# Slot scalars by one turn and four small SyncE transfers per sequence, with the instruction lists laid out anew behind the third projection

## The chip, the cores and the metric

The kernel runs on the 8 cores of one Trainium2 chip. Each core computes 2 of the 16 sequences, with no exchange between cores. The metric is the device time of the slowest core in microseconds. A core has five engines that run instruction lists of their own and meet through semaphores: TensorE (PE in the profile), VectorE (DVE), ScalarE (ACT), GpSimd (POOL) and SyncE (SP), which here only issues transfers.

## The reference, cut to what matters

```python
# x: (16, 256, 128); D=128, H=2 heads of 64, M=128 features, FF=512; E=16 experts, EF=256, cap=32
q, k, v = (x @ Wq, x @ Wk, x @ Wv)            # per head; q and k scaled by 64**-0.25
qp, kp = phi(q, omega), phi(k, omega)         # exp(z - max z) / sqrt(M) + 1e-6, z = proj - |x|^2/2
num, den = causal linear attention            # sum over s' <= s of (qp . kp) v and of (qp . kp)
h = layernorm(x + (num / den) @ Wo, eps=1e6) * gamma + beta
x = layernorm(x + relu(h @ W1 + b1) @ W2 + b2)
logits = silu(x @ router_w1) @ router_w2      # (256 tokens, 16 experts)
probs = softmax over the tokens, per expert
w, idx = top_k(probs, 32)                     # each expert picks 32 of 256 tokens
w = w / (sum of w + 1e-9)
g = x[idx]                                    # gather, (16, 32, 128)
y = (silu(g @ w1[e]) * (g @ w2[e])) @ w3[e] * w
x = layernorm(x + scatter_add(idx, y))
```

## The kernel before

The two sequences of a core are `b` = 0 and 1, each with `T` = 2 blocks of 128 tokens (`t`). Every engine has a list of calls such as `relu(b, t, pair)`, written out by hand in one order at the end of its part of the code; the engine takes them strictly in that order, and each call waits on semaphores for what it reads. No planner works at run time: the order of these lists is what the diff changes.

The stages are: feature and value projections of `xT`; exponentials with the row maxima from DVE; transposes of the features; scores, mask, attention; the first norm (`sums`, `moments`, POOL's `inv_std`, `normalise`); feed-forward (`transpose_ffn`, `ffn_in`, `ffn_up`, `relu`, `ffn_down`, `ffn_out`); second norm, written `n` = 1, whose scale `rstd` enters the router through `router_silu`; router (`transpose_router`, `router_in`, `router_hidden`, `router_silu`, `transpose_silu`, `silu_in`, `router_logits`).

Then comes the choice of tokens. The logits of a sequence lie as 16 experts x 256 tokens. DVE finds the 32 largest of each row in four rounds of 8: `top` (MAX8), `take` (replaces them by a very small number) and `where` (their positions). POOL turns the positions of each round into floats (`as_float`) and writes them onto a diagonal (`index_row`), DVE does this for the last round (`last_index_row`), and PE's `spread` (line 950) multiplies by ones, so that each of 128 partitions has all 512 positions. `one_hot` compares with the token number, and `gather` multiplies x2 by it. x2 is kept as a high and a low part, by ACT's `high_part` and POOL's `low_part`. ACT's `row_sums` and `chosen_exps` give the softmax weights.

The 16 experts are worked off in four quads `q` of 4 experts x 32 slots = 128 rows: `gate_value`, `gate_silu`, `gated`, `transpose_hidden`, `hidden`, `expert_down`, `weighted` and `weighted_low`, and at the end `combine`, which multiplies by a 0/1 matrix `place` made by POOL, adding back x2. `keep_warm(b, n, count)` issues bf16 matmuls of constants into a bank whose result nobody reads.

`place` and `weighted` want for each slot, on its own partition, its token position and its weight: the tile `slot`, 128 partitions x 2 x 4 quads. Before, DVE transposes `idxf` (positions, experts x slots) and `wgt` (weights) apart as 32x32 blocks into `turned`. ACT then copies each by four small activations, one for each group of 32 partitions (`slots(b, n)`, line 426):

```python
by_quad = turned[b][:, n, 0:E].rearrange("c (q j) -> c j q", j=EQ)
for j in range(EQ):
    op = act.activation(slot[b][j * CAP:(j + 1) * CAP, n, :], by_quad[:, j, :], ACT.Copy)
```

POOL's `places(b, q)` waits for the first of these (`n` = 0, positions), and `weighted(b, 0)` for both. SyncE's queue is idle from the last weight load (issued at about 14 us) until the stores.

## Time and profile before

| | us |
|---|---|
| median of 3 runs | 64.9 (64.69 to 65.0) |
| the profiled execution: its own time | 65.14 |
| the profiled execution: span of its slowest core | 63.3 (all cores 62.3 to 63.3) |

| engine | busy us | share of the span | instructions |
|---|---|---|---|
| PE | 55.8 | 88% | 461 |
| DVE | 39.3 | 62% | 140 |
| ACT | 40.6 | 64% | 123 |
| POOL | 24.6 | 39% | 65 |

The span runs from the first to the last instruction of a core; the profiled execution's own time is 1.84 us longer, for what lies around it. PE's busy time includes the fillers of `keep_warm` (29 matmuls, line 825). In the chain of waits "issue" is a wait that the profile can't name. A row of an engine in order of time merges neighbours of the same line; a duration runs from start to result, so a following independent instruction may begin somewhat earlier.

### The profile page before, as it was taken

The page shows a single profiled execution, that of the slowest core. Times are in us where ns is not written, and L with a number is a line of the kernel's source. Part 1 is how long each engine was busy: PE and PEld are TensorE (multiplying, and loading weights), DVE is VectorE, ACT ScalarE, POOL GpSimd, SP SyncE. Part 2 cuts the span into 40 slices and gives each one's busy share as a digit, 9 for nine tenths or more (in the row PEclk, how much of TensorE's full clock was granted, in tenths as well). Part 3 has the DMA queues.
Part 4 walks back from the last instruction along what each step waited for, and adds up shares of the span by engine and source line. Part 5 has one row for each costly group of instructions (what it writes and reads, how often), then busy time and mean ns, then how long its engine had stood idle before and what let it go on. Part 6 is the DMA issues. An engine that isn't in the chain of part 4 may idle for free.

```text
span 63.3 us, 1378 instructions; the slowest of 8 cores (62.3 to 63.3 us)
## 1 busy us (share of the span) xinstructions
PE 55.8 (88%) x461; PEld 35.6 (56%) x461; DVE 39.3 (62%) x140; ACT 40.6 (64%) x123; POOL 24.6 (39%) x65
## 2 busy tenths in 40 slices
PE   4999889999999999999999879999998999997000
PEld 1335256789999997997543233317245536776000
DVE  0002433367998878385999899989154636458930
ACT  0632078899702998998448879499999998611000
POOL 6970000003330326233197449990000299602820
PEclk9999999999999999999999999999999999999955
DMA  0798943999999999998300000000000000000022
GB/s 0 201 156 173 271 127 84 270 285 375 417 339 246 295 295 310 305 321 339 124 21 0 0 10 5 0 0 0 0 0 0 10 0 0 0 0 10 0 83 83
DMA packets 3543, 8.16 MB, mean 129 GB/s; under 512 B 464, under 2 KB 2256, under 8 KB 3024
## 3 DMA queue, kind: packets, MB, share of 16 engines
q1 hardware_dynamic: 3104, 7.48, 38.6%
q10 hardware_dynamic: 432, 0.59, 3.5%
q8 instruction: 4, 0.07, 0.4%
q14 instruction: 3, 0.02, 0.1%
HBM read 7.81 MB, written 0.26 MB: 127 GB/s over the span
## 4 chain that ended last, share of the span: by engine, by line
PE 55%; ACT 13%; DVE 12%; DMA 10%; issue 2%; SPq 1%; POOL 1%; POOLq 1%; ACTq 0%
DMA xT<-in_xT 10%; PE bank L975 8%; PE bank L996 7%; PE bank L896 5%; PE bank L858 4%; PE bank L887 4%; PE bank L984 4%; PE bank L911 4%; ACT reluT L376 3%; PE bank L878 3%; PE bank L1013 3%; PE bank L869 3%; DVE idx L631 3%; PE bank L959 3%; PE bank L825 2%; PE bank L921 2%
## 5 line engine op out<-in xcount | busy, mean ns | idle before, releaser
L258 POOL TENSOR_TENSOR rstd<-mv,minus_half 128x1 f32<-128x1 f32 x12 | 6.6, 558 | 15.5 <-DVE mv L596 15.5
L289 POOL TENSOR_SCALAR place<-iota,slot 128x256 fp32r<-128x256 f32 x8 | 7.3, 916 | 7.7 <-ACT slot L426 7.7
L825 PE MATMUL bank<-const-bfloat16-1.0 128*128 128x512 bf16 x29 | 9.3, 449 | 0.8 <-PEq L1170 0.8
L975 PE MATMUL bank<-wgv,xg 128*32 128x512 f32 x64 | 8.1, 600 | 0.5 <-ACT xg L431 0.5
L354 ACT ACTIVATE feat<-bank,negmax 128x128 f32<-128x128 f32 x16 | 4.6, 374 | 2.0 <-DVE negmax L550 2.0
L550 DVE TENSOR_REDUCE negmax<-bank 128x4 f32<-128x512 f32 x4 | 2.8, 692 | 4.6 <-PE bank L858 4.6
L825 PEld LDWEIGHTS bank<-const-bfloat16-1.0 128*128 128x128 bf16 x29 | 2.8, 111 | 4.9 <-issue 4.0
L250 POOL TENSOR_TENSOR resid<-x_tok,b2r 128x256 f32<-128x256 f32 x2 | 1.5, 727 | 9.8 <-DMA b2r<-in_b 9.8
L681 DVE SCALAR_TENSOR_TENSOR yehl<-bank,slot,yehl 128x128 fp32r<-128x128 f32 x8 | 2.8, 350 | 3.6 <-ACT yehl L447 3.6
L996 PE MATMUL bank<-wdn,hT 128*32 128x128 f32 x128 | 4.9, 277 | 0.0
L376 ACT ACTIVATE reluT<-bank,cols 128x128 f32<-128x128 f32 x16 | 4.6, 371 | 0.3 <-PE bank L911 0.3
L858 PE MATMUL bank<-wfeat,xT 128*128 128x512 f32 x8 | 4.3, 615 | 0.5 <-DMA xT<-in_xT 0.5
L921 PE MATMUL bank<-wf,reluT 128*128 128x128 f32 x32 | 4.6, 277 | 0.0
L676 DVE TENSOR_TENSOR hm<-sg,bank 128x256 f32<-128x256 f32 x8 | 3.3, 417 | 2.0 <-ACT sg L436 2.0
L996 PEld LDWEIGHTS bank<-wdn,hT 128*32 128x32 f32 x128 | 3.2, 109 | 2.2 <-ACT hT L440 1.2
L911 PE MATMUL bank<-zT,wf 128*128 128x128 f32 x32 | 4.4, 275 | 0.0
L447 ACT ACTIVATE yehl<-bank,slot 128x128 fp32r<-128x128 f32 x8 | 3.0, 370 | 2.2 <-PE bank L996 2.1
L921 PEld LDWEIGHTS bank<-wf,reluT 128*128 128x128 f32 x32 | 4.2, 195 | 0.1
L911 PEld LDWEIGHTS bank<-zT,wf 128*128 128x128 f32 x32 | 4.0, 192 | 0.0
L540 DVE TENSOR_SCALAR wfeat<-bank 128x256 f32<-128x256 f32 x1 | 0.4, 425 | 5.6 <-PE bank L832 5.6
L369 ACT ACTIVATE zT<-bank,cols 128x128 f32<-128x128 f32 x4 | 1.9, 465 | 3.0 <-PE bank L902 3.0
L436 ACT ACTIVATE sg<-bank 128x256 f32<-128x256 f32 x8 | 3.1, 390 | 0.7 <-PE bank L975 0.6
(112 smaller groups left out, 127.5 us busy)
## 6 DMA issues: line engine op xcount, KB each, us to landing
wgv<-in_wgv SPq DMA_DIRECT2D x4, 1024.0 KB, 15.7
wdn<-in_wdn SPq DMA_DIRECT2D x4, 512.0 KB, 15.2
xT<-in_xT SPq DMA_DIRECT2D x2, 128.0 KB, 4.7
wf<-in_W ACTq DMA_DIRECT2D x1, 256.0 KB, 6.4
x_tok<-in_x SPq DMA_DIRECT2D x2, 128.0 KB, 6.8
wf<-in_wf SPq DMA_DIRECT2D x1, 256.0 KB, 6.4
out<-outs SPq DMA_DIRECT2D x2, 128.0 KB, 2.1
w_qk<-in_w_qk ACTq DMA_DIRECT2D x1, 192.0 KB, 3.3
```

Source lines behind the costliest of these rows:

```text
L258: pool.tensor_tensor(rstd[n][b][:, t:t + 1], mv[n][b][:, t, 1:2], minus_half[:, t:t + 1], ALU.pow).then_inc(s_rstd[b][t], 1)
L289: pool.tensor_scalar(place[b][:, q, :], iota[:], slot[b][:, 0, q:q + 1], None, ALU.is_equal).then_inc(s_place[b], 1)
L354: op = act.activation(feat[b][:, t, f, :], ps(b, 2 * t)[:, f * M:(f + 1) * M], ACT.Exp, bias=negmax[b][:, t, f:f + 1])
L376: op = act.activation(reluT[b][:, t, c, :], ps(b, 2 * t + 1 - pair)[:, n * P:(n + 1) * P], ACT.Relu, bias=cols[:, 2 + c:3 + c])
L676: dve.tensor_tensor(hm[b][:, q, :], sg[b][:, q, :], ps(b, q % 2)[:, EF:2 * EF], ALU.mult).then_inc(s_hm[b], 1)
L825: pe.matmul(ps(b, n), warm[:, 0:P], warm, start=True, stop=True)
L858: pe.matmul(ps(b, 2 * t), xT[:, b, t * P:(t + 1) * P], wfeat[:].rearrange("p f m -> p (f m)"), start=True, stop=True).then_inc(s_proj[b], 1)
L896: op = pe.matmul(ps(b, 2 * t + 1)[:, h * w:(h + 1) * w], score[t][b][:, h, n, :], vs[b][:, n, h, :], start=(n == 0), stop=(n == t))
L911: op = pe.matmul(ps(b, 2 * t + 1 - pair)[:, n * P:(n + 1) * P], wf1[:, c * P:(c + 1) * P], zT[b][:, t], start=True, stop=True)
L921: op = pe.matmul(ps(b, 2 * t + 1)[:, 0:D], reluT[b][:, t, c, :], wf2[:, c, :], start=(c == 0), stop=(c == FC - 1))
L975: op = pe.matmul(ps(b, q % 2)[j * CAP:(j + 1) * CAP, :], xg[b][:, e * CAP:(e + 1) * CAP], wgv[:, e].rearrange("p n f -> p (n f)"), start=T ...
L996: op = pe.matmul(ps(b, 3)[j * CAP:(j + 1) * CAP, 0:D], hT[b][:, q, c, j * CAP:(j + 1) * CAP], wdn[:, q * EQ + j, c, :], start=(c == 0), st ...
```

## The change

Three things change.

1. The slots. The positions as floats and the weights now lie in one tile `picked` (32 x 2 x 32), DVE transposes it by one instruction (`turn(b)`), and SyncE moves the result by four transfers of 32 partitions x 2 x 4 floats (1 KB) per sequence. All 16 small copies leave ACT. Both `places` and `weighted` now wait for all four transfers, and hence positions too wait for the weights.
2. For a quad's four values to lie together in `turned`, the router's last columns come permuted from the host, and `idx_row` is written in that order. The number of elements is the same.
3. The lists of PE, ACT, DVE and POOL are in another order, from behind the third projection on. Eight fillers are left out: the late ones are now 1, 1, 1, 2, 2, 3 and 1 in place of 3, 3, 2, 5, 4 and 2.

```diff
@@ SyncE @@
+            def slots(b):
+                sp.wait_ge(s_turn[b], 1)
+                for j in range(EQ):
+                    sp.dma_start(slot[b][j * CAP:(j + 1) * CAP], turned[b][:, :, j * Q:(j + 1) * Q]).then_inc(s_slot[b], 16)
+            slots(0)
+            slots(1)
@@ GpSimd @@
-                pool.memset(idxf[b][:], 0.0).then_inc(s_set, 1)
-                pool.memset(wgt[b][:], 0.0).then_inc(s_set, 1)
+                pool.memset(picked[b][:], 0.0).then_inc(s_set, 1)
-                pool.wait_ge(s_slot[b], 1)
+                pool.wait_ge(s_slot[b], 16 * EQ)
+            residual(1)
             inv_std(0, 0, 1)
             inv_std(0, 1, 1)
-            residual(1)
...
@@ ScalarE @@
-            def slots(b, n):
-                act.wait_ge(s_turn[b], n + 1)
-                by_quad = turned[b][:, n, 0:E].rearrange("c (q j) -> c j q", j=EQ)
-                for j in range(EQ):
-                    op = act.activation(slot[b][j * CAP:(j + 1) * CAP, n, :], by_quad[:, j, :], ACT.Copy)
-                op.then_inc(s_slot[b], 1)
                 if q == 0:
-                    act.wait_ge(s_slot[b], 2)
+                    act.wait_ge(s_slot[b], 16 * EQ)
...
@@ VectorE @@
-            def turn(b, n):
-                src = (idxf, wgt)[n]
-                if n == 0:
-                    dve.wait_ge(s_idxf[b], ROUNDS)
-                    dve.wait_ge(s_set, 3 + T + 3 * B)
-                else:
-                    dve.wait_ge(s_wgt[b], 3)
-                dve.transpose(turned[b][:, n, :], src[b][:]).then_inc(s_turn[b], 1)
+            def turn(b):
+                dve.wait_ge(s_idxf[b], ROUNDS)
+                dve.wait_ge(s_wgt[b], 3)
+                dve.transpose(turned[b][:].rearrange("c n e -> c (n e)"), picked[b][:].rearrange("e n c -> e (n c)")).then_inc(s_turn[b], 1)
             feature_weights(1)
+            value_weights()
             maxima(0, 0)
-            value_weights()
             maxima(1, 0)
+            constants()
...
@@ TensorE @@
             router_logits(1, 1)
-            keep_warm(0, 1, 5)
             spread(0)
-            keep_warm(0, 3, 4)
+            keep_warm(0, 3, 3)
             gather(0, 0)
             gate_value(0, 0)
-            keep_warm(0, 3, 2)
+            keep_warm(0, 3, 1)
             gather(0, 1)
...
```

Three places show how the lists changed. In the rows a name ends in the number of its sequence (`reluT1` belongs to sequence 1), and a line number is that of the kernel it is from.

ACT behind the feed-forward of sequence 0, before. `zT` is `ffn_in`, `y2T` is `router_in`, `rsilu` is `router_silu`, `rsiluT` is `silu_in`:

```order
L376 ACTIVATE reluT0<-bank,cols 128x128 x4
L387 ACTIVATE y2T0<-bank 128x128
L369 ACTIVATE zT1<-bank,cols 128x128
L393 ACT_TABLE_LOAD
L393 ACTIVATE rsilu0<-bank,rstd1_0 128x128
L387 ACTIVATE y2T0<-bank 128x128
L376 ACTIVATE reluT1<-bank,cols 128x128 x4
L393 ACTIVATE rsilu0<-bank,rstd1_0 128x128
L398 ACTIVATE rsiluT0<-bank 128x128
L387 ACTIVATE y2T1<-bank 128x128
L398 ACTIVATE rsiluT0<-bank 128x128
```

And now:

```order
L384 ACTIVATE reluT0<-bank,cols 128x128 x4
L395 ACTIVATE y2T0<-bank 128x128
L401 ACT_TABLE_LOAD
L401 ACTIVATE rsilu0<-bank,rstd1_0 128x128
L395 ACTIVATE y2T0<-bank 128x128
L377 ACTIVATE zT1<-bank,cols 128x128
L401 ACTIVATE rsilu0<-bank,rstd1_0 128x128
L406 ACTIVATE rsiluT0<-bank 128x128
L395 ACTIVATE y2T1<-bank 128x128
L406 ACTIVATE rsiluT0<-bank 128x128
L384 ACTIVATE reluT1<-bank,cols 128x128 x4
```

`zT1` moved behind the table load and `router_in(0, 1)`, and the four `relu` of sequence 1 moved behind both silus of sequence 0 and three copies of the router.

PE at the same place, before. `zhat` feeds `transpose_ffn`, `y2` feeds `transpose_router`, `reluT` feeds `ffn_down`, `y2T` feeds `router_hidden`:

```order
L911 MATMUL bank<-zT0,wf1 128x128 x4
L927 MATMUL bank<-ident,y20 128x128
L902 MATMUL bank<-ident,zhat1 128x128
L921 MATMUL bank<-wf2,reluT1 128x128 x2
L921 MATMUL bank<-wf2,reluT0 128x128 x4
L911 MATMUL bank<-zT1,wf1 128x128 x2
L933 MATMUL bank<-rwc,y2T0 128x128
L927 MATMUL bank<-ident,y20 128x128
```

And now:

```order
L900 MATMUL bank<-zT0,wf1 128x128 x4
L916 MATMUL bank<-ident,y20 128x128
L910 MATMUL bank<-wf2,reluT1 128x128 x2
L910 MATMUL bank<-wf2,reluT0 128x128 x4
L922 MATMUL bank<-rwc,y2T0 128x128
L891 MATMUL bank<-ident,zhat1 128x128
L916 MATMUL bank<-ident,y20 128x128
L910 MATMUL bank<-wf2,reluT1 128x128 x2
```

`transpose_ffn(1, 1)` (`zhat1`) stands behind `router_hidden(0, 0)` (`y2T0`), no longer ahead of six matmuls of `ffn_down`.

DVE at the start of the top-k of sequence 0, before. `MAX`, `MATCH_REPLACE` and `MAX_INDEX` are `top`, `take` and `where`; `y21` is `ffn_out(1, 1)`, followed by its `sums` and `moments`:

```order
L608 TENSOR_TENSOR y21<-bank,resid1 128x128
L590 BN_STATS stats<-y21 128x6
L620 MAX val0<-bank 16x8
L626 MATCH_REPLACE left1_0<-val0,bank 16x256
L596 BN_AGGR mv1_1<-stats 128x2
L620 MAX val0<-left1_0 16x8
L631 MAX_INDEX idx0<-val0,bank 16x8
L626 MATCH_REPLACE left0_0<-val0,left1_0 16x256
L631 MAX_INDEX idx0<-val0,left1_0 16x8
L620 MAX val0<-left0_0 16x8
L626 MATCH_REPLACE left1_0<-val0,left0_0 16x256
L631 MAX_INDEX idx0<-val0,left0_0 16x8
```

And now:

```order
L615 MAX val0<-bank 16x8
L621 MATCH_REPLACE left1_0<-val0,bank 16x256
L626 MAX_INDEX idx0<-val0,bank 16x8
L615 MAX val0<-left1_0 16x8
L626 MAX_INDEX idx0<-val0,left1_0 16x8
L603 TENSOR_TENSOR y21<-bank,resid1 128x128
L621 MATCH_REPLACE left0_0<-val0,left1_0 16x256
L585 BN_STATS stats<-y21 128x6
L615 MAX val0<-left0_0 16x8
L591 BN_AGGR mv1_1<-stats 128x2
L621 MATCH_REPLACE left1_0<-val0,left0_0 16x256
L626 MAX_INDEX idx0<-val0,left0_0 16x8
```

The top-k of sequence 0 begins ahead of `ffn_out(1, 1)` and takes this and the `sums` of the same block in between.

## Rows read from the trace of the kernel before

**Rows 1.** Busy time by stretch: engine busy us (x instructions), then PEclk, DMA share, GB/s
```profile
30.00:35.50 5.50, 5.31 (x28) 2.18 (x26) 5.33 (x23) 3.58 (x12) 3.43 (x11) 1.00 0.12 48
35.50:44.00 8.50, 7.98 (x64) 3.42 (x64) 8.01 (x31) 6.93 (x22) 5.55 (x12) 1.00 0.01 3
48.00:55.00 7.00, 6.95 (x124) 4.14 (x125) 3.41 (x11) 6.34 (x25) 4.52 (x5) 1.00 0.01 2
58.10:63.30 5.20, 0.11 (x1) 0.00 (x0) 2.60 (x10) 0.00 (x0) 2.18 (x4) 0.70 0.17 50
```

**Rows 2.** Chain of waits: start us, us, what
```profile
35.84 0.97 PE bank L825 x4
...
46.71 0.20 ACT slot L426
```

**Rows 3.** PE in order of time: start us, us, engine, line, operation, [idle before]
```profile
24.32 0.27 PE L927 MATMUL bank<-ident,y 128*128 128x128 f32 x1
...
24.69 0.33 PE L902 MATMUL bank<-ident,zhat 128*128 128x128 f32 x1
...
24.86 1.50 PE L921 MATMUL bank<-wf,reluT 128*128 128x128 f32 x12
...
29.71 0.61 PE L942 MATMUL bank<-rsiluT,rw 128*16 128x128 f32 x4
```

**Rows 4.** ACT in order of time, 25 to 29 us
```profile
25.77 1.28 ACT L393 ACT_TABLE_LOAD   x1
...
27.49 1.21 ACT L376 ACTIVATE reluT<-bank,cols 128x128 f32<-128x128 f32 x4
...
28.59 0.37 ACT L393 ACTIVATE rsilu<-bank,rstd 128x128 f32<-128x128 f32 x1
```

**Rows 5.** DVE in order of time, 23 to 36 us
```profile
23.89 0.74 DVE L601 TENSOR_SCALAR zhat<-y,mv,rstd 128x128 f32<-128x128 f32 x1
...
29.82 0.29 DVE L608 TENSOR_TENSOR y<-bank,resid 128x128 f32<-128x128 f32 x1
...
30.36 0.42 DVE L620 MAX8 val<-bank 16x8 f32<-16x256 f32 x1
...
35.05 0.28 DVE L637 TENSOR_TENSOR idx_row<-idx,ident 16x128 bf16<-16x128 uint32 x1
```

**Rows 6.** POOL in order of time, 23 to 28 us
```profile
23.82 0.73 POOL L250 TENSOR_TENSOR resid<-x_tok,b2r 128x256 f32<-128x256 f32 x1
...
27.32 0.55 POOL L258 TENSOR_TENSOR rstd<-mv,minus_half 128x1 f32<-128x1 f32 x1 [1.63 <-DVE mv L596]
```

**Rows 7.** PE in order of time, the two spread matmuls
```profile
35.47 0.37 PE L950 MATMUL bank<-idx_row,ones_bf 16*128 16x512 bf16 x1 [0.16 <-DVE idx_row L637]
...
42.38 0.37 PE L950 MATMUL bank<-idx_row,ones_bf 16*128 16x512 bf16 x1
```

**Rows 8.** ACT in order of time, 33 to 51 us
```profile
33.77 1.28 ACT L412 ACT_TABLE_LOAD   x1
...
37.47 0.38 ACT L431 ACTIVATE xg<-bank 128x256 f32<-128x256 f32 x1 [0.36 <-PE bank L959]
...
49.40 1.73 ACT L426 ACTIVATE slot<-turned 32x4 f32<-32x4 f32 x8
```

**Rows 9.** SyncE's queue in order of time, then DMA issues (KB each, median us to landing)
```profile
1.24 0.43 SPq L199 DMA_DIRECT2D cols<-in_cols  x1
...
out<-outs SPq DMA_DIRECT2D x2, 128.0 KB, 2.1
...
cols<-in_cols SPq DMA_DIRECT2D x1, 3.0 KB, 3.0
```

**Rows 10.** POOL in order of time, the place masks
```profile
50.34 4.52 POOL L289 TENSOR_SCALAR place<-iota,slot 128x256 fp32r<-128x256 f32 x5 [7.66 <-ACT slot L426]
```

**Rows 11.** DVE in order of time, a transpose
```profile
43.65 0.20 DVE L672 STREAM_TRANSPOSE turned<-wgt 32x32 f32<-32x32 f32 x1
```

**Rows 12.** PE in order of time, the first fillers
```profile
0.83 3.57 PE L825 MATMUL bank<-const-bfloat16-1.0 128*128 128x512 bf16 x8 [0.83 <-PEq L1170]
```

More of the change, by code:

```diff
@@ L492, in _ @@
             row_sums(0)
-            slots(0, 0)
             chosen_exps(0)
             gathered(0, 0)
+            high_part(1, 0)
+            gate_silu(0, 0)
             high_part(1, 1)
-            gate_silu(0, 0)
             gathered(0, 1)
             gate_silu(0, 1)
+            row_sums(1)
             hidden(0, 0)
-            row_sums(1)
             chosen_exps(1)
-            hidden(0, 1)
             gathered(1, 0)
             gate_silu(0, 2)
-            slots(0, 1)
+            gate_silu(0, 3)
             gate_silu(1, 0)
@@ L509, in _ @@
             gate_silu(1, 1)
+            hidden(0, 1)
             gathered(1, 1)
-            gate_silu(0, 3)
             hidden(0, 2)
@@ L514, in _ @@
             weighted(0, 1)
[L515 to L516 removed]
+            hidden(0, 3)
+            hidden(1, 1)
             weighted(1, 0)
+            weighted(0, 2)
             gate_silu(1, 2)
[L519 to L521 removed]
+            weighted(1, 1)
+            weighted(0, 3)
             gate_silu(1, 3)
[L523 removed]
             hidden(1, 2)
[L525 removed]
             weighted(1, 2)
@@ L739, in _ @@
             normalise(1, 1, 0)
-            ffn_out(1, 1)
-            sums(1, 1, 1)
+            normalise(1, 0, 1)
             top(0, 0)
             take(0, 0)
-            moments(1, 1, 1)
-            top(0, 1)
-            where(0, 0)
-            take(0, 1)
-            where(0, 1)
-            top(0, 2)
+            where(0, 0)
+            top(0, 1)
+            where(0, 1)
+            ffn_out(1, 1)
+            take(0, 1)
+            sums(1, 1, 1)
+            top(0, 2)
+            moments(1, 1, 1)
             take(0, 2)
@@ L754, in _ @@
             last_index_row(0)
+            normalise(1, 1, 1)
             top(1, 0)
-            turn(0, 0)
             one_hot(0, 0)
+            take(1, 0)
             where(1, 0)
-            take(1, 0)
-            normalise(1, 1, 1)
             top(1, 1)
@@ L1047, in _ @@
             ffn_up(1, 0, 0)
+            ffn_up(1, 0, 1)
+            transpose_ffn(0, 1)
             ffn_down(0, 0, 0)
-            transpose_ffn(0, 1)
-            ffn_up(1, 0, 1)
             ffn_down(0, 0, 1)
```

163 lines of the change are left out of this document (78 added, 85 removed).

## The prediction

> **What bounds the kernel now.** I read the busy shares by stretch first, then the chain of waits, then each engine in order of time around the places where the lists change. The stretches [rows 1] show three regimes. From 30.0 to 35.5 TensorE (PE) is busy 5.31 of 5.50 us, but partly with fillers (L825), while VectorE (DVE) is busy 5.33 of 5.50: this is the serial top-k of sequence 0. From 35.5 to 44.0 DVE is still full (8.01 of 8.50). From 48 to 55 PE is busy 6.95 of 7.00 us with real work and ScalarE (ACT) 6.34. From 58.1 to the end nothing runs on PE; 5.2 us of last norm and store remain, and the change leaves that part its operations. So time can be won (a) by starting the top-k of sequence 0 earlier, (b) by shortening what stands between it and the packed stretch, and (c) only a little inside the packed stretch, where just 0.05 us of PE's idle time is left from 48 to 55. The copies into `slot` do lie on the chain [rows 2], yet PE had other work beside most of them.
>
> **Part 1, up to 24 us.** PE, ACT and DVE exchange neighbours, with the same operations. `value_weights` now precedes `maxima(0, 0)` on DVE. A 128x128 piece costs DVE 0.29 [rows 5], so this one of twice the size delays the first exponentials by 0.3 to 0.6 us. Their reader, `transpose_features(0, 0)`, stands behind four more projections on PE, so I charge nothing, and 0.3 as the worst. `residual(1)` on GpSimd (POOL) moves from beside `normalise(0, 1, 1)` to beside `normalise(0, 1, 0)`. Before, that normalise took 0.74 us while `residual(1)` ran from 23.82 for 0.73 [rows 5, 6]. The two ended together, which looks like one waiting for the other. The wait is thus moved, not removed: its old victim was on the way of PE, its new one has some slack. I take -0.1 for this part, between -0.3 and +0.3.
> The Trainium skill ("SBUF — State Buffer", section on the two separate sides) says that VectorE and GpSimd share a port pair held exclusively for a whole instruction. The row agrees in size: 0.74 beside 0.73. By the rule the new place would cost its victim up to 0.4 us, inside the bound above.
>
> **Part 2, sequence 0's router ahead of sequence 1's feed-forward.** On PE `transpose_ffn(1, 1)` stood in front of the six matmuls of `ffn_down(1,0,0)`, `(0,1,0)` and `(0,1,1)`. It began at 24.69, 0.37 after the transpose before it, where one takes 0.11 in a row, and the matmuls at 24.86 [rows 3]: 0.26 of waiting and 0.17 for itself. It now follows `router_hidden(0, 0)`. With part 1 that brings `ffn_out(0, 1)` and all that hangs on it forward by 0.5 to 0.7. On ACT the table load at 25.77, which has only `rstd` to wait for, stood behind the `zT` of sequence 1 [rows 4]. It should start near 25.25 and end near 26.55. Then `rsilu0` of block 1 (28.59) had four `relu` of sequence 1 ahead of it, 1.21 us from 27.49 [rows 4]. These leave. What holds it now is the later of two: `rstd` of that block, read at 27.32 plus 0.55 = 27.87 on POOL [rows 6], which moves 0.45 forward with `ffn_out(0, 1)`, giving 27.42; and `router_hidden(0, 1)` on PE near 27.50. So it starts near 27.55, 1.05 earlier. Next, before, `ffn_down(1, 1, 1)` (0.45 of issue) ran between the transpose of `rsilu` and the logits, which began at 29.71 and let MAX8 start at 30.36, after an add and a statistics pass of sequence 1 (0.29 each) [rows 3, 5]. Now: 27.55 + 0.37 activation + 0.33 transpose + 0.28 copy + 0.39 logits + 4 hand-overs of 0.04 = 29.08 (the pieces by their like: 0.37 and 0.61 for four matmuls in [rows 3, 4], 0.27 for a transpose without a wait ahead, a plain copy somewhat under a scaled one). MAX8 of `val0` starts 1.3 earlier. Bounds: -1.5 and -0.8 (if `ffn_in(1, 1)`, 0.35 on ACT, or a hand-over lands badly).
> The top-k itself becomes longer. From 30.36 to the end of `idx_row` at 35.33 [rows 5] it took 4.97 us. Two operations of sequence 1 move into it, an add and a statistics pass, about 0.21 of issue each: +0.42. `where(0, 0)` no longer follows `top(0, 1)`, which gains nothing. Thus the last index row of sequence 0 stands at 29.07 + 5.41 = 34.48, 0.85 earlier.
>
> **Part 3, sequence 1's logits: what is late next.** `spread(0)` (L950, 35.47 [rows 7]) stands on PE behind `router_logits(1, 1)`, and `top(1, 0)` on DVE ahead of `one_hot(0, 0)`. Both need sequence 1's last logits. Their path now starts at `moments(1, 1, 1)` inside the top-k, about 3.3 us after its start (32.4). Then 0.20 itself, 0.55 rstd on POOL [rows 6], the same 0.37, 0.33, 0.28 and 0.39 as above and 5 hand-overs of 0.04 give 34.7. `spread(0)` comes at 34.48 + 0.14 = 34.62, so this ties: 0.1 is lost at worst if all goes by these rows, and each tenth more on this path is a tenth of the gain. `spread(0)` -0.85, and after it three fillers (0.24 each [rows 2]) instead of four, which end before `hot0` is there.
> ACT loads the exponential table at 33.77 before [rows 8]. Now `row_sums(0)` follows `silu_in(1, 1)`, which ends near 34.2, so the load runs from 34.3 to 35.6, and 0.37 + 0.18 of sums, 0.3 of `chosen_exps` and hand-overs make ACT free at 36.4. `xg0` came at 37.47 [rows 8] and is due at 36.45: ready just in time, because the four slot copies that stood between (0.21 each, with a wait) are gone. `gate_value(0, 0)` then begins at 36.87 for 37.91, -1.0. One filler instead of two follows it (-0.24).
> DVE, full in this stretch [rows 1], sets `spread(1)`, 42.38 before [rows 7]. In it the `turn` (0.18) leaves and `normalise(1, 1, 1)` (0.25) moves ahead of `one_hot(0, 0)`. Summing its list from 35.07 gives the last row of sequence 1 at 41.06 and `spread(1)` at 41.2, -1.15.
>
> **Part 4, the slots.** Removed: 16 copies on ACT of 0.21 (eight took 1.73 [rows 8]), 3.4 us, and two of four transposes (0.20 [rows 11]). The one of 32x64 is not in the trace; between 0.20 and 0.40, I take 0.25. Added: four transfers of 1 KB each on SyncE's queue. A transfer of 3 KB cost 0.43 of queue and landed 3.0 after its issue, in the crowded start; the 128 KB store landed 2.1 after its issue, on idle queues [rows 9]. Less the 0.5 of issue in it that is 1.6 to 2.6 after the last issue. I take 1.6, since the queues are idle at 42 too. `turn(0)` ends near 41.8: +0.05 + 4 x 0.47 + 1.6 = 45.35, upper bound 46.4. Its first reader that matters is `weighted(0, 0)` on ACT. Behind two table loads of 1.28, `gathered(1, 0)` and three silus, ACT comes to it at 45.7. So the landing is covered by 0.35. If it is late, `gate_silu(1, 1)`, `hidden(0, 1)` and `gathered(1, 1)` are queued behind it, and PE waits for `hidden(0, 1)`: up to 0.7. `slot1`: SyncE free at 43.75, landing 47.2, needed at 48.9. On POOL the eight `place` need 0.90 each (five took 4.52 [rows 10]). From 45.4, with a wait for `slot1`, they end by 52.7. The last of sequence 0 is needed near 54, the last of sequence 1 near 56: covered by 1.3.
> The Trainium skill ("DMA: Bandwidth & Descriptors", rules for kernel authors) tells one to coalesce many small transfers, and gives about 2.0 us fixed for one in its anatomy section. By that figure, an estimate, `slot0` would land at 45.8, 0.05 behind ACT: nothing to speak of. The 2.1 of the store agrees.
>
> **Part 5, the packed stretch.** By the same bookkeeping `gate_value(1, 1)` ends near 45.6, and the stretch to the last combine has the same work as before; ACT's relief leaves fewer waits. The shift at `gate_value(1, 3)` (51.4 before) is -1.15 and could grow to -1.4 at the end. Since small waits that I can't see only add, I take -1.1 at the end of the combine, and the same for the end, as the last 5.2 us stay.
> Sum for the profiled execution: span 63.3 - 1.1 = 62.2, time 65.14 - 1.1 = 64.0. The median of the runs shown is 64.9, 0.24 below the profiled time, so 63.8.
>
> **Rivals.**
> A, the gain dies between the top-k and `spread(0)`. The path of part 3 has no slack: were `moments(1, 1, 1)` or its rstd on POOL (which first does `low_part(0, 0)`, behind ACT) late by 0.8, logits, `spread(0)`, `one_hot(0, 0)` and ACT's table load shift with it. Then only the filler and slot savings remain, 0.2: 64.7. For it: a tie of three queues. Against it: PE has 0.5 of idle time there in my count.
> B, the slots land late, as the 3 KB row has it: 46.4 to 46.6 in place of 45.7. ACT and then PE lose 0.7, so 64.9 - 0.4 = 64.5. For it: that row. Against it: the row's crowded queues.
> C, slower: the granted clock falls. Before, it stands at 1.00 in all stretches with work and falls, to a mean of 0.70 in [rows 1], only once PE had stopped at 58.1. The lists drop eight of nineteen late fillers, and by my count PE is busy about 6.1 of 8.1 us from 29 to 37, where it was busy 97% before. If that is enough to bring the lower level (1.2 GHz for 2.4), a 512-column filler takes 0.45 (eight took 3.57 at the very start [rows 12]) instead of 0.24, and gather and gate matmuls with it: for the four gate and gather groups from 35.8 to 41, 3.2 us of PE on the path, +1.5 to +3, against -1.1: 65.3 to 66.8, I say 65.9. It decides as soon as more than 1.1 us of the path's matmuls run at the lower level. Against it: no pause of PE above 0.6 in my count. The Trainium skill's "TensorE: Matmul & The Clock Gate" names these two levels and ties them to how busy PE has been; the trace shows the fall only after PE's work ended.
> That the change doesn't do what it says is excluded for the slots; the router's columns are reordered in the input, so each quad's four values lie together.
>
> **How the numbers follow.** Forecast (gain 0.7 to 1.7, so 63.2 to 64.2): 0.46. A: 0.22. B: 0.16. C: 0.16. About 0.3 us (0.5%) is what a measurement of this kernel can tell from no change. Faster holds the forecast, most of B (0.14) and a little of A (0.05): 0.65. Same: 0.18, nearly all of A. Slower: C and a mishap of part 1, 0.17. The range reaches from 63.0 (the gain of 1.4 at the end of the combine, and a little) to 65.3, where C begins; some 0.05 lies below and 0.14 above.
>
> **What would show it.** Right: `MAX8 val0` first at 29.0 to 29.5; `idx_row` of DVE ending by 34.7; `spread(0)` within 0.2 of it; `xg0` near 36.5; `yehl0` first waiting for PE or nothing, not for a transfer; PE above 97% busy from 48 on; the clock at 1.00 to the end of PE's work. Wrong: ACT idle before `yehl0` until a landing (B); L950 waiting for logits and DVE idle ahead of `MAX8 val1` (A); fillers of 0.45 and a granted clock under 1.00 between 33 and 45 (C); a start of `ffn_up` later than before (part 1).

## The result, and the profile of the changed kernel

The changed kernel took 64.82 us, median of 20 runs (63.72 to 69.59), beside 65.13 us for the kernel before, median of 20 runs on the same chip (64.69 to 66.43). Some executions of either were disturbed at the clock; the ratio leaves them out, and so shows a larger gain than the two medians. It is 0.9855, 95% interval 0.9819 to 0.9891, a gain of 0.94 us where 1.1 was forecast. The same kernel in a later session gave 0.9917 (0.9859 to 0.9975), a gain of 0.54 us. Both intervals lie on the faster side, and the gain is somewhere between 0.25% and 1.8%.

The profiled execution took 64.48 us and its slowest core spanned 62.6 (62.2 forecast). From the changed kernel's page, its head, the busy times and PE's granted clock in 40 slices:

```profile
span 62.6 us, 1348 instructions; the slowest of 8 cores (61.1 to 62.6 us)
PE 54.0 (86%) x452; PEld 34.6 (55%) x453; DVE 39.2 (63%) x138; ACT 37.7 (60%) x107; POOL 24.6 (39%) x63
...
PEclk9999999999999999999999999999999999999998
```

The same stretches as in [rows 1], for core 6 of the changed kernel, with the packed stretch unchanged in place:

```profile
30.00:35.50 5.50, 5.17 (x29) 2.79 (x30) 5.36 (x23) 2.88 (x11) 3.20 (x9) 1.00 0.00 0
...
48.00:55.00 7.00, 7.00 (x128) 4.56 (x127) 2.52 (x8) 4.57 (x14) 6.29 (x8) 1.00 0.02 3
```

ACT fell from 6.34 to 4.57 us between 48 and 55 (the eight copies of sequence 1, 1.73 us in [rows 8], are gone), the granted clock stayed at 1.00, and PE has no idle time left there, where 0.05 us was before. Spans of whole cores compare badly, though. The feature projections of sequence 1 can't start before its `xT` has landed, and they started between 7.0 and 8.7 us on the eight cores of this one execution. Core 6 is the slowest only because it started last. On PE, with the idle time ahead in brackets:

```profile
8.71 1.10 PE L847 MATMUL bank<-wfeat,xT 128*128 128x512 f32 x2 [1.61 <-DMA xT<-in_xT]
```

So I cut each core's time from there (this pair of `wfeat,xT` matmuls, the "start" in what follows) at five events: the first `ffn_up`, the first MAX8 of sequence 0, `spread(0)`, `spread(1)` and the end of the last combine. These lengths agree within 0.03 us on all cores of an execution unless a range is given (of "maxima first" and "part 2 back" one core each has 15.67 and 15.68 in the last stage), so a change of 0.1 us is visible in them where whole runs differ by 1 us.

| kernel | start to ffn_up | to MAX8 | to spread(0) | to spread(1) | to the end of combine | sum |
|---|---|---|---|---|---|---|
| before | 12.37 | 9.88 | 5.11 | 6.91 | 15.82 | 50.09 |
| changed | 12.23-12.60 | 9.01 | 5.65 | 6.46 | 15.59 | 48.94-49.31 |
| slots alone | 12.38 | 9.87 | 5.11 | 6.88 | 17.05-17.64 | 51.3-51.9 |
| slots alone, turn(1) early | 12.35-12.98 | 9.87 | 5.11 | 6.88 | 16.09 | 50.3-51.0 |
| lists alone | 12.2-12.8 | 9.00 | 5.55 | 7.10 | 17.70 | 51.6-52.2 |
| lists alone, copies spread | 12.2-12.6 | 9.00 | 5.55 | 6.85 | 17.28 | 50.9-51.3 |
| maxima first | 12.24 | 9.01 | 5.65 | 6.46 | 15.59 | 49.0 |
| residual(1) back | 12.23-12.60 | 9.10 | 5.66 | 6.46 | 15.59 | 49.0-49.4 |
| part 2 back | 12.2-12.6 | 9.91 | 5.66 | 6.46 | 15.59 | 49.9-50.2 |
| nineteen fillers | 12.2-12.6 | 9.01 | 6.86 | 6.67 | 15.50 | 50.3-50.7 |
| no late fillers | 12.2-12.6 | 9.00 | 5.66 | 7.66-9.31 | 15.50 | 50.4-52.1 |
| low part earlier | 12.25 | 9.00 | 5.55 | 6.48 | 15.59 | 48.9 |
| one filler less | 12.25 | 9.02 | 5.55 | 6.48 | 15.59, three cores 15.8-16.6 | 48.9-49.9 |

The start of PE's top-k part and the two spreads on core 6, which answer to [rows 7], [rows 5] and [rows 8], in order of time (PE, DVE, ACT apart):

```profile
35.19 0.39 PE L931 MATMUL bank<-rsiluT,rw 128*16 128x128 f32 x2
35.61 0.37 PE L938 MATMUL bank<-idx_row,ones_bf 16*128 16x512 bf16 x1
...
42.07 0.39 PE L938 MATMUL bank<-idx_row,ones_bf 16*128 16x512 bf16 x1
```

```profile
29.96 0.42 DVE L615 MAX8 val<-bank 16x8 f32<-16x256 f32 x1
...
35.05 0.42 DVE L632 TENSOR_TENSOR idx_row<-idx,ident 16x128 bf16<-16x128 uint32 x1
```

```profile
37.61 0.38 ACT L430 ACTIVATE xg<-bank 128x256 f32<-128x256 f32 x1 [0.22 <-PE bank L947]
```

The last logits (L931) begin at 35.19 and DVE's index row ends at 35.47, both right ahead of `spread(0)` at 35.61: the tie that part 3 counted on is there. The index row is the later one. `spread(0)` stands 0.14 behind its end, as before (35.33 to 35.47), while PE could have taken it 0.32 behind the start of the logits, as it does in the kernel with the low part earlier (35.91 to 36.23), that is at 35.51.

### The profile page after: what moved, and what is told of

Read it like the earlier page. It is cut to its first block, busy times and chain, and to the rows that moved or that the text cites. A ratio compares the mean times of both kernels' runs of the same rounds, so it can differ in the third digit from the quotient of the medians.

```text
span 62.6 us, 1348 instructions; the slowest of 8 cores (61.1 to 62.6 us)
## 1 busy us (share of the span) xinstructions
PE 54.0 (86%) x452; PEld 34.6 (55%) x453; DVE 39.2 (63%) x138; ACT 37.7 (60%) x107; POOL 24.6 (39%) x63
## 4 chain that ended last, share of the span: by engine, by line
PE 48%; DVE 23%; DMA 11%; ACT 6%; issue 3%; POOL 2%; SPq 1%; POOLq 1%
PE bank L963 12%; DMA xT<-in_xT 11%; PE bank L984 7%; PE bank L972 5%; PE bank L847 4%; PE bank L947 4%; DVE y L577 3%; PE bank L1001 3%; DVE idx L626 3%; DVE val L615 2%; PE bank L858 2%; DVE left L621 2%; DVE stats L585 2%; ACT L401 2%; DVE score L553 2%
## 5 line engine op out<-in xcount | busy, mean ns | idle before, releaser
L814 PE MATMUL bank<-const-bfloat16-1.0 128*128 128x512 bf16 x20 | 7.3, 479 | 0.8 <-PEq L1162 0.8
L814 PEld LDWEIGHTS bank<-const-bfloat16-1.0 128*128 128x128 bf16 x21 | 2.2, 119 | 4.0 <-issue 3.7
L279 POOL CAST picked<-idx 16x8 f32<-16x8 uint32 x8 | 1.6, 194 | 5.8 <-DVE idx L626 5.7
```

The source lines that it names most:

```text
L814: pe.matmul(ps(b, n), warm[:, 0:P], warm, start=True, stop=True)
```

## The experiments

Each kernel is the changed one or the one before with the edit shown. Ratios are to the kernel before on the same chip.

### The two halves of the change, each alone

**Slots alone**: the new transfers with the old lists. The masks of sequence 0 move behind the index rows of sequence 1 on POOL, since they now wait for weights too.

```diff
  # lists of before, mechanism of after
- slots(0, 0) slots(0, 1) slots(1, 0) slots(1, 1)     (ACT)
- turn(b, 0) ... turn(b, 1)                           (DVE)
+ turn(b) in the place of turn(b, 1)                  (DVE)
+ places(0, 0..2) directly ahead of places(1, 0)      (POOL)
```

> The slots go by one turn and four SyncE transfers, but all lists keep the order of the kernel before (three of POOL's place masks had to move behind index_row(1, *), since they now wait for the weights; fillers as before). Theory (the gain of 0.9 us comes from the lists ahead of spread(0), the slots are worth at most 0.3): from MAX8 of sequence 0 to spread(0) 5.1 us as before, from spread(1) to the end of the last combine 15.6 to 15.9 (before 15.8), time within 0.3 us of before. Rival (ACT's relief of 16 copies, 3.4 us, carries the gain): spread(1) to the end at 15.0 or less, time 0.6 to 1.0 us below before. Third: POOL's masks, all late now, end after PE wants them: time above before by up to 1 us.

Measured 67.01 us, ratio 1.0241 (1.0179 to 1.0303): slower by 1.6 us, where no change within 0.3 was expected. The chain of waits on core 0 of this kernel, from 45 us on:

```profile
45.46 0.39 ACT sg L435
...
45.88 0.42 DVE hm L667
...
46.73 0.24 DVE turned L663
...
48.26 0.60 SPq L215
...
48.90 3.40 DMA slot<-turned
...
52.38 0.37 ACT yehl L446
```

In the old list `turn(1)` stands behind `gated(0, 2)`, which waits for a silu on ACT until 45.85. The transpose runs at 46.73, the transfers follow, the last lands at 52.3, and ACT's `weighted(1, 0)`, with all that is queued behind it, waits for 3.08 us. PE is busy 5.61 of 7.00 us from 48 to 55. The lateness has two parts: the transpose comes late, and the last transfer, which then meets an instruction fetch (below), took 2.93 to 3.50 us to land on the eight cores, in place of some 1.8. There is another wait, for sequence 0: ACT stood 1.19 us until the slots of `weighted(0, 0)` had landed at 47.23. POOL's masks, the third cause named ahead, were not what PE waited for: on core 0 the last mask of sequence 0 ended at 56.00 and its matmuls ran from 56.94.

**The same with the turn early**, the only edit being on DVE:

```diff
- gated(0, 2)
  weights(1, 1) weights(1, 2) turn(1)
+ gated(0, 2)
```

> Slots only, as in e1_slots_only, with one swap on DVE: the last two weights steps and turn(1) of sequence 1 ahead of gated(0, 2), whose silu comes only after a table load. In e1 the turn came at 46.7 on core 0 and the last transfer landed at 52.3, and ACT's yehl of sequence 1 with PE behind it waited for it. Theory (the place of turn(1) in DVE's list, not the transfers as such, costs e1 its 1.7 us): turn(1) near 44.9, last landing 49.0 to 50.0, spread(1) to the end back at 15.6 to 16.0 from 17.5, time within 0.4 us of before. Rival (transfers on the path are slow wherever they stand): a landing after 51 and 16.8 or more.

Measured 65.64 us, ratio 1.0077 (1.0005 to 1.0149). The last stage shrank from 17.05-17.64 to 16.09: the place of one transpose cost 1.0 to 1.6 us. At its new place the last transfer also lands sooner after its issue, in 1.75 to 2.78 us, so part of this is the fetch that it no longer meets so badly. Still ACT waits for a landing, here on core 0:

```profile
47.51 0.37 ACT L446 ACTIVATE yehl<-bank,slot 128x128 fp32r<-128x128 f32 x1 [1.19 <-DMA slot<-turned]
```

This is `weighted(0, 0)`, and the wait is the same 1.19 as in the kernel above: the transpose of sequence 0 ends at 43.60, the last of its transfers lands at 47.42, and ACT was free at 46.32. So in the two forms tried the transfers are no gain with the old lists. Once `turn(1)` is early enough, `turn(0)` is what DVE comes to too late.

**Lists alone**: the new order with ACT's copies. In this first form all eight copies of sequence 1 stand ahead of `weighted(1, 0)`.

```diff
+ slots(0, 0) ahead of chosen_exps(0), slots(0, 1) ahead of gate_silu(1, 0)    (ACT)
+ slots(1, 0), slots(1, 1) ahead of weighted(1, 0)                             (ACT)
+ turn(b, 0) and turn(b, 1) for turn(b)                                        (DVE)
+ last_as_float(0) behind index_row(0, 2)                                      (POOL)
```

> The changed lists and fillers, but the slots by ACT's 16 copies and four turns as before (last_as_float(0) on POOL one place earlier, so that the first turn can run). Theory: the way to MAX8 and to spread(0) is that of the changed kernel (MAX8 9.0 us after the first ffn_up, spread(0) 5.65 after MAX8), and the tail from spread(1) is 0.2 to 0.5 longer than its 15.6 because the copies are back on ACT; time 0.4 to 0.9 us below before. Rival (slots carry it): time within 0.3 of before or above.

Measured 67.00 us, ratio 1.0253 (1.0185 to 1.032), where a gain of 0.4 to 0.9 was expected. The stages up to `spread(0)` have the whole gain of the new lists; the last one gives it back. ACT and PE of this kernel, core 1, in order of time:

```profile
50.50 1.74 ACT L426 ACTIVATE slot<-turned 32x4 f32<-32x4 f32 x8
52.33 0.63 ACT L447 ACTIVATE yehl<-bank,slot 128x128 fp32r<-128x128 f32 x2
...
53.19 1.08 PE L996 MATMUL bank<-wdn,hT 128*32 128x128 f32 x32 [1.14 <-issue]
```

The 1.74 us of copies delay `weighted(1, 0)`, and PE then stands idle for 1.14 us, from 52.05.

**Lists alone with the copies spread** tests whether only my placing was bad:

```diff
  # against the kernel above
- slots(0, 0) ahead of chosen_exps(0);     slots(1, 0) ahead of weighted(1, 0)
+ slots(0, 0) behind gathered(0, 1);       slots(1, 0) behind gathered(1, 1)
- slots(0, 1) ahead of gate_silu(1, 0)
+ slots(0, 1) ahead of weighted(0, 0)
```

> Lists only, as in e2_lists_only, but ACT's copies spread out to where ACT idles or where their readers are near: slots(0, 0) behind gathered(0, 1), slots(0, 1) ahead of weighted(0, 0), slots(1, 0) behind gathered(1, 1), slots(1, 1) ahead of weighted(1, 0). Theory (with the sequence-1 work moved, ACT has no free 0.86 us left where the copies can go, so the new lists need the copies gone): xg0 0.7 earlier than in e2, spread(1) to the end 16.2 to 17.4, time 0.2 to 1.2 us above the changed kernel. Rival (only my places in e2 were bad): time within 0.3 of the changed kernel, spread(1) to the end 15.6 to 15.9.

Measured 66.47 us, ratio 1.0214 (0.9956 to 1.0471), an interval that by itself allows no change; the stages are clearer. The last one is 17.28 for 17.70, and 6.85 for 7.10 between the spreads. Better than the first form and still 1.7 us behind the changed kernel in the last stage. Within the two placings tried, the new lists need the copies gone, and by the two kernels before them the transfers need the new lists. Neither half was a gain by itself in any form tried.

### Part 1

**Maxima first**: the swap on DVE taken back.

```diff
- value_weights()
  maxima(0, 0)
+ value_weights()
```

> The changed kernel with one pair swapped on DVE: maxima(0, 0) ahead of value_weights again. Theory (the copy of 0.42 us ahead of the first maxima delays ACT's first exponentials and all behind them, and on cores whose inputs land early PE idles 0.15 to 0.35 for it): from project(1, 0) to the first ffn_up 12.2 to 12.3 on all cores instead of 12.23 to 12.60, time 0.1 to 0.3 us below the changed kernel, ratio to before 0.981 to 0.985. Rival (the spread over the cores comes from the router weights' or other landings): 12.2 to 12.6 stays, no change of time.

Measured 64.38 us, ratio 0.9839 (0.9764 to 0.9914). The first stage is 12.22 to 12.26 on all eight cores, where the changed kernel has 12.23 to 12.60, with everything behind it unchanged. `value_weights` ahead of the first maxima costs up to 0.37 us, on five of the eight cores of the first profiled execution (and on seven of the second, below). This swap lies ahead of the third projection, so the new order begins a little earlier than the list of changes says. DVE and ACT on core 1 of the changed kernel, then on core 1 here (their starts are 7.75 and 7.84):

```profile
7.87 0.42 DVE L541 COPY wvo<-bank 128x256 f32<-128x256 f32 x1 [1.81 <-PE bank L830]
8.21 1.40 DVE L545 TENSOR_REDUCE negmax<-bank 128x4 f32<-128x512 f32 x2
...
8.93 1.14 ACT L362 ACTIVATE feat<-bank,negmax 128x128 f32<-128x128 f32 x4 [2.96 <-DVE negmax L545]
...
11.46 0.67 ACT L369 ACTIVATE featT<-bank 128x512 f32<-128x512 f32 x1
```

```profile
7.53 0.69 DVE L545 TENSOR_REDUCE negmax<-bank 128x4 f32<-128x512 f32 x1 [1.47 <-PE bank L847]
...
8.25 1.14 ACT L362 ACTIVATE feat<-bank,negmax 128x128 f32<-128x128 f32 x4 [2.29 <-DVE negmax L545]
...
11.16 0.61 ACT L369 ACTIVATE featT<-bank 128x512 f32<-128x512 f32 x1
```

The first maxima start at 8.21 in place of 7.53, behind the `wvo` copy, the first exponentials 0.68 later, and ACT's copy of the transposed features still 0.30 later. The kernels can't be told apart by the whole time: in the profiled execution of the changed kernel the two cores that started last, 3 and 6, paid nothing. Core 4, which started early, paid nothing either; what decides which cores pay isn't shown.

**Residual back**: `residual(1)` on POOL behind `inv_std(0, 1, 1)` again.

```diff
- residual(1)
  inv_std(0, 0, 1)
  inv_std(0, 1, 1)
+ residual(1)
```

> The changed kernel with POOL's residual(1) back behind inv_std(0, 1, 1). Theory (residual(1) and a normalise on DVE exclude each other): normalise(0, 1, 0) falls from 0.67 to 0.34 us and the way from project(1, 0) to the first ffn_up shrinks by up to 0.1, or stays if that wait was covered; a normalise near 24 us takes 0.7 instead of 0.34, MAX8 up to 0.3 later after ffn_up. Rival (the 0.67 has another cause): both durations stay.

Measured 64.54 us, ratio 0.9843 (0.9729 to 0.9957). `normalise` on DVE, first in this kernel (core 4), then in the changed one (core 6):

```profile
19.59 0.34 DVE L596 TENSOR_SCALAR zhat<-y,mv,rstd 128x128 f32<-128x128 f32 x1
...
24.23 0.69 DVE L596 TENSOR_SCALAR zhat<-y,mv,rstd 128x128 f32<-128x128 f32 x1
```

```profile
19.62 0.67 DVE L596 TENSOR_SCALAR zhat<-y,mv,rstd 128x128 f32<-128x128 f32 x1
...
24.44 0.34 DVE L596 TENSOR_SCALAR zhat<-y,mv,rstd 128x128 f32<-128x128 f32 x1
```

Whichever stands beside `residual(1)` takes twice its time. At the old place this costs 0.09 us of the second stage (9.10 for 9.01), at the new one nothing.

### Part 2 and the top-k

**Part 2 back**: close to the old order of ACT and PE between `relu` and the router's logits, with DVE's list left new.

```diff
- relu(1, 1, 0) relu(1, 1, 1) behind the silus of sequence 0     (ACT)
+ relu(1, 1, 0) relu(1, 1, 1) ahead of router_silu(0, 1)
+ ffn_in(1, 1) ahead of router_silu(0, 0)
+ transpose_ffn(1, 1) ahead of ffn_down(1, 0, 0)                 (PE)
+ ffn_up(1, 1, 0) ffn_up(1, 1, 1) ahead of router_hidden(0, 1)
```

> The changed kernel with part 2 of the prediction undone on PE and ACT: transpose_ffn(1, 1) again ahead of the six ffn_down matmuls, ffn_in(1, 1) ahead of router_silu(0, 0), both ffn_up(1, 1, *) ahead of router_hidden(0, 1) and the four relu of sequence 1 ahead of router_silu(0, 1). Theory (this reordering is what brings MAX8 forward): from the first ffn_up to MAX8 9.5 to 9.9 us instead of 9.0 (before 9.88), and the time 0.4 to 0.9 us above the changed kernel. Rival (DVE's order does it: the top-k ahead of ffn_out(1, 1)): 9.0 to 9.3.

Measured 65.16 us, ratio 1.001 (0.9967 to 1.0053). The second stage is back at 9.91, with all other stages as in the changed kernel. So these moves are worth 0.9 us, and without them no gain is left. The rival named ahead, that DVE's new order brings MAX8 forward, is out: that order is still in this kernel. The four moves weren't tried one by one. By whole times the step is less sharp: the changed kernel beside it had 0.9859 to 0.9975, which just overlaps.

**Low part earlier**: POOL's `low_part(0, 1)` ahead of `index_row(0, 2)` (and ACT's `high_part(0, 1)` ahead of `router_silu(1, 1)`, which it needs), on top of maxima first.

> A version meant to be faster: the changed kernel with maxima(0, 0) ahead of value_weights, high_part(0, 1) ahead of router_silu(1, 1) on ACT, where ACT waits 0.76 for rstd, and low_part(0, 1) ahead of index_row(0, 2) on POOL. Theory (POOL's low_part beside DVE's last index row stretched that row from 0.28 to 0.42): the row takes 0.28 to 0.32, MAX8 to spread(0) 5.52 to 5.60 instead of 5.65, and project(1, 0) to ffn_up 12.24 on all cores; ratio to before 0.978 to 0.985. Rival (logits of sequence 1 stand as late as the row): 5.63 to 5.66 stays.

Measured 64.82 us, ratio 0.9857 (0.9748 to 0.9966), a little short of the 0.978 to 0.985 expected. DVE's last index row here (core 6), with the start of this core 0.7 us later than in the changed kernel:

```profile
35.77 0.28 DVE L632 TENSOR_TENSOR idx_row<-idx,ident 16x128 bf16<-16x128 uint32 x1
```

It takes 0.28 again, as in [rows 5], where the changed kernel has 0.42 beside POOL's

```profile
34.88 0.44 POOL L272 TENSOR_TENSOR x2hl<-x,x2hl 128x128 fp32r<-128x128 f32 x1
```

The stage is 5.55 for 5.65: 0.10 of the 0.14, as now the logits are the later of the two. The sum is 48.9 on every core, where the changed kernel has 48.94 at best. In whole times it can't be told from the changed kernel.

### The fillers

**Nineteen fillers**: the new lists with the late fillers of before (3, 3, 2, 5, 4, 2).

> The changed kernel with the nineteen late fillers of before at the corresponding places. Theory (of the eight removed, only those between silu transposes and logits of sequence 1 and the five ahead of spread(0) stand on a path that now ties): MAX8 to spread(0) 0.5 to 1.3 longer than 5.65, time 0.5 to 1.5 us above the changed kernel. Rival (fillers fit into PE's waits as before): MAX8 to spread(0) 5.65 to 5.8 and time unchanged within 0.3.

Measured 66.48 us, ratio 1.028 (1.0073 to 1.0487), 1.2 us more between MAX8 and `spread(0)` and 0.2 more from there to `spread(1)`. PE of this kernel, core 7:

```profile
35.30 0.39 PE L931 MATMUL bank<-rsiluT,rw 128*16 128x128 f32 x2
35.63 1.26 PE L814 MATMUL bank<-const-bfloat16-1.0 128*128 128x512 bf16 x5
36.82 0.38 PE L938 MATMUL bank<-idx_row,ones_bf 16*128 16x512 bf16 x1
```

Before, the last logits came early enough for five fillers to end ahead of `spread(0)`. In the new lists logits and index row tie, and the same five fillers stand on the path with their full 1.2 us.

**No late fillers**: all eleven that the changed kernel keeps are dropped.

> The changed kernel without any of its eleven late fillers. Theory (the clock is kept by the real matmuls, the fillers stand off the path): granted clock 1.00 until PE's work ends, MAX8 to spread(0) still 5.65, spread(0) to spread(1) within 0.1 of 6.46, time within 0.3 us of the changed kernel. Rival (the clock rival of the prediction, in its strongest form): the granted clock falls under 1.00 between 33 and 45 us, a gather of four matmuls takes 1.2 us instead of 0.6 and the time is 1 to 3 us above.

Measured 67.02 us, ratio 1.0316 (1.0113 to 1.0519). Here the expectation (the clock stays) was wrong: the granted clock fell to the lower level on every core, and in all four executions the mean clock of each core is 0.92 to 0.957, where the two profiled ones of the changed kernel have 0.97 to 1.00. Core 4, by stretch, then its PE rows:

```profile
34.00:36.00 2.00, 1.09 (x4) 0.34 (x4) 1.91 (x7) 1.76 (x5) 0.84 (x3) 0.93 0.00 0
36.00:38.00 2.00, 1.22 (x4) 0.93 (x4) 2.00 (x7) 1.28 (x7) 0.60 (x3) 0.50 0.00 0
38.00:40.00 2.00, 1.86 (x8) 0.20 (x8) 1.70 (x8) 1.57 (x3) 1.17 (x4) 0.50 0.03 8
40.00:42.00 2.00, 2.00 (x12) 1.13 (x12) 1.44 (x7) 0.96 (x3) 0.94 (x3) 0.50 0.00 0
42.00:45.00 3.00, 3.00 (x27) 0.77 (x19) 1.86 (x7) 2.01 (x4) 0.41 (x2) 0.91 0.00 0
...
36.44 1.22 PE L947 MATMUL bank<-hot,x2hl 128*128 128x256 f32 x4 [0.85 <-DVE hot L643]
38.14 1.93 PE L963 MATMUL bank<-wgv,xg 128*32 128x512 f32 x8 [0.47 <-ACT xg L430]
```

A gather takes 1.22 in place of 0.74 and the gate matmuls 1.93 in place of 1.07. From `spread(0)` to `spread(1)` this costs 1.2 to 2.85 us, near the 1.5 to 3 of rival C. So C's mechanism exists in this program, and the eleven fillers keep it away. Whether fewer than all eleven would do was tried for one of them only, next.

**One filler less** takes `keep_warm(0, 3, 1)` behind `gate_value(0, 0)` out of the kernel with the low part earlier.

> e9_low_part without the filler behind gate_value(0, 0). Theory (gather(0, 1) behind it is ready, but DVE's top-k of sequence 1 sets spread(1)): spread(0) to spread(1) 6.3 to 6.5 as before, time within 0.2 us of e9, clock at 1.00. Rival (the filler is on the path): 6.2 and 0.2 us less. Clock rival: granted clock under 1.00 and more than 0.5 us above.

Measured 65.12 us, ratio 0.9977 (0.9933 to 1.0021), above the 0.9857 that it was expected to stay within 0.2 us of. The clock stayed at 1.00 and the first four stages are unchanged, so this filler costs nothing on the path and its removal brings nothing there. But on cores 2, 5 and 7 the last stage is 16.61, 16.42 and 15.76, and core 2 shows why for the first two. SyncE's queue and ACT's waits there:

```profile
41.55 6.23 SPq L215 DMA_DIRECT2D slot<-turned  x8
...
ACT yehl L446 <- DMA slot<-turned: 0.9, 1, 0.9
...
44.00:48.00 4.00, 3.05 (x29) 1.53 (x29) 1.82 (x6) 2.77 (x9) 1.12 (x2) 1.00 0.07 4
```

The eight issues take 6.23 us where they take 5.20 on core 0 of the same execution. The packets of the transfers on core 2, of which one of the first transfer's groups came late:

```
start  bytes  kind         packets  last end
42.2   16384  instruction  1        43.56   (1376 ns)
43.0   16     transfer     60       43.07
43.6   16     transfer     4        43.61
```

A 16 KB instruction fetch lasted 1.38 us, from 42.19 to 43.56. Four packets of the first slot transfer, a sixteenth of its 64, ended just behind it, as if the fetch had held one of the core's 16 DMA engines, and the second issue took 1.64 us (42.30 to 43.94) for 0.60. `slot0` landed at 46.37, ACT waited 0.90 us for it, and PE was busy 3.05 of 4.00 us. Core 5 is alike. Core 7 waited 0.55 us for sequence 1's slots instead, whose last transfer landed 2.97 us after its issue, behind an 8 KB fetch. Where the 16 KB fetch falls goes with the lists: in eight profiled executions of kernels that keep the eleven fillers (the changed one twice) it began 8.0 to 8.8 us behind the first MAX8, on all 64 cores, and in this one 8.9 to 13.5, which reaches the slot transfers. This is one execution, and by what mechanism one instruction shifts the fetch isn't shown. That it explains the whole of 0.9977 against 0.9857 isn't shown either, as the intervals overlap.

### The changed kernel again

> The changed kernel itself once more, to have it beside e9_low_part on the same chip. Every theory: ratio to before 0.982 to 0.989, the same stage lengths as in its first profile (MAX8 to spread(0) 5.65, spread(0) to spread(1) 6.46, spread(1) to the end 15.59).

Measured 65.00 us, ratio 0.9917 (0.9859 to 0.9975), with the stages of the first profile: 9.0, 5.65, 6.46 and 15.58. The first stage is 12.58 to 12.60 on seven cores and 12.23 on the one that started last. The ratio lies above the 0.982 to 0.989 that were expected.

## Why the prediction held, and where its steps missed

| step | predicted | measured |
|---|---|---|
| part 1, start to ffn_up | -0.1 | -0.14 to +0.23 |
| part 2, ffn_up to MAX8 | -1.2 | -0.87 |
| top-k, MAX8 to spread(0) | +0.45 | +0.54 |
| part 3, spread(0) to spread(1) | -0.3 | -0.45 |
| part 5, to the end of the combine | +0.05 | -0.23 |
| sum | -1.1 | -0.78 to -1.15 |

The verdict and the size hold, and the mechanism of the largest term does too (part 2 back: 0.9 us gone). That the sum fits so well is in part luck: part 2 and the top-k gave 0.42 less than summed, parts 3 and 5 gave 0.43 more.

**Part 1.** "I charge nothing" for `value_weights` was wrong on five of eight cores: up to 0.37 us (maxima first), a little over the bound of 0.3. The step that failed is the cover. I looked at the first reader of the exponentials on PE, and that was covered (10.49 against 10.53 on core 1). But ACT's own list behind them was late too, down to `featT`, and PE's scores, which read that, began 0.22 later from the start of the stage (12.18 - 7.75 against 12.05 - 7.84). The other half, the residual, went as written: the wait moved, the new victim had slack. DVE's 0.34 us becomes 0.67 to 0.69 beside POOL's 0.72, and both end within 0.1 us of each other. The Trainium skill ("SBUF — State Buffer", the two separate sides) has VectorE and GpSimd lock a shared port pair for a whole instruction; the trace agrees.

**Part 2.** -0.87 and not -1.2. The changed kernel's ACT, core 6, all 0.47 later than core 0 of before by its start of `ffn_up`:

```profile
26.00 1.28 ACT L401 ACT_TABLE_LOAD   x1
27.29 0.37 ACT L401 ACTIVATE rsilu<-bank,rstd 128x128 f32<-128x128 f32 x1
27.56 0.27 ACT L395 ACTIVATE y2T<-bank 128x128 f32<-128x128 f32 x1
...
28.41 0.37 ACT L401 ACTIVATE rsilu<-bank,rstd 128x128 f32<-128x128 f32 x1 [0.23 <-PE bank L922]
```

I let the second silu wait for `router_hidden(0, 1)` at 27.50. But that reads `y2T`, which stands in ACT's list behind the table load and the first silu. The load ends at 27.28, 0.26 later than assumed, then come silu and `y2T`, and `router_hidden` runs from 27.88 for 0.49. The silu starts at 28.41, in the time of before 27.94 in place of 27.55. From there to MAX8 my sum had 1.53 and the trace has 1.55. So one link was left out and the rest was right.

**Top-k.** +0.54 for +0.45: the 0.14 by which the last index row is longer (0.42 for 0.28) beside `low_part(0, 1)`, which part 3 hadn't looked for. The kernel with the low part earlier gave 0.10 back. The two operations that moved in cost 0.40 where 0.42 was summed.

**Part 3 and rival A.** The tie of logits and index row came out with the logits 0.1 early (35.51 against 35.61), so they cost nothing. ACT was in time for `xg0`, which was waiting for PE, but this gained nothing: `gate_value(0, 0)` begins 2.44 behind `spread(0)`, before (37.91 - 35.47) as now (38.05 - 35.61), where the prediction had it 0.15 sooner. In both the four gather matmuls begin 1.23 behind `spread(0)`, once `hot0` is there; the filler and the copies ahead of this had been covered. DVE's list gave 6.46 to `spread(1)` where 6.61 was summed. It is 6.67 with nineteen fillers and 6.85 with the copies spread, so both savings are in it; they weren't parted further. Rival A didn't happen. Its remainder was mis-sized, though: "only the filler and slot savings remain, 0.2" prices eight fillers at next to nothing. With the new lists they are worth 1.2 us (nineteen fillers). A gain that exists only because something else was moved should be priced with it.

**Part 4 and rival B.** On the path of `slot0`, core 6:

```profile
42.86 5.19 SPq L215 DMA_DIRECT2D slot<-turned  x8
...
46.74 0.38 ACT L446 ACTIVATE yehl<-bank,slot 128x128 fp32r<-128x128 f32 x1
...
47.17 1.84 POOL L297 TENSOR_SCALAR place<-iota,slot 128x256 fp32r<-128x256 f32 x2 [5.10 <-DMA slot<-turned]
```

The transpose, from 42.60, took 0.23 (0.25 taken). Eight issues in 5.19 us make 0.65 for one, not 0.47, and a landing comes 1.8 us (median) behind the start of its issue. The last of four landed at 46.65, 3.82 behind the transpose's end where 3.55 was summed, and ACT began at 46.74. Where ACT really waits it begins 0.08 behind the landing (47.23 to 47.31 with slots alone), so the cover was 0.01 us and not 0.35, and 0.00 to 0.03 on the other cores. That rival B missed these executions was luck, and on core 2 with one filler less it happened, with 0.90 us of waiting. Its chance of 0.16 was low for that margin. For sequence 1 the prediction had 1.7 us of cover (47.2 against 48.9). On core 6 the last transfer landed at 49.64 with ACT free at about 49.9, and on cores 0 and 5 ACT waited, as in this row of core 0:

```profile
49.35 0.62 ACT L446 ACTIVATE yehl<-bank,slot 128x128 fp32r<-128x128 f32 x2 [0.42 <-DMA slot<-turned]
```

This cost nothing, since PE's result for the same instruction came hardly earlier: the last stage is 15.61 and 15.58 there. A wait of 0.55 (core 7 with one filler less) cost 0.17. The masks were covered, though they ended at 55.13, 1.8 later than summed if the later start of core 6 is taken off; PE's last matmuls with them began at 57.39.

The figure of about 2.0 us that the prediction takes from the Trainium skill ("DMA: Bandwidth & Descriptors") stands there for transfers issued by GpSimd. For these, issued by SyncE, the trace has 1.75 to 1.8 from the start of an issue to the landing where nothing else ran.

The interaction is what the prediction had no step for. It priced slots and lists one after the other and would have given each a small gain alone. In their first forms they cost 1.6 us each alone, in the better ones 0.5 and, by the sum of stages, 0.8 to 1.2.

**Rival C.** The clock stayed at 1.00, PE having been busy 6.13 of 6.50 us from 29.0 to 35.5. So the case against C held for eight dropped fillers, but the count under it was wrong: the prediction had PE busy for 6.1 of 8.1 us from 29 to 37, and it was 7.50 of 8.00. Without late fillers PE was busy 5.58 of those 8.00 us on core 4, and 1.09 of 2.00 from 34 to 36; then the clock stood at 0.50. The Trainium skill ("TensorE: Matmul & The Clock Gate") ties the level to how busy PE has been, and this run agrees.

**Part 5.** The last stage gained 0.23 where nothing was counted. PE had a gap of 0.18 there before (the row below, on core 0 of the kernel before), 0.13 of it ahead of 48 and 0.05 behind. The changed kernel has no idle time from 44 to 55, and this accounts for 0.18 of it; the rest is open.

```profile
48.05 0.44 PE L984 MATMUL bank<-ident,hm 128*128 128x128 f32 x2 [0.18 <-DVE hm L676]
```

## What to carry to other kernels

When a transfer replaces small operations on a busy engine, ask first when its source is ready in the lists as they stand: the same mechanism cost 1.6 us in the old order, and in the new one the lists without it lost 1.7 us in the last stage. Ask also what margin its landing has: here it was 0.01 us, and moving one filler used it up. Fillers that end ahead of a wait are free only while something else ends later; once the two paths tie, each one on the path costs its full length, while those in real gaps still hold the clock. Compare stages from a common event, on all cores, since the arrival of the inputs moves whole spans by more than a change is worth.
